# Fused attention and expert layer: where the maxima matmuls, the block table and the expert blocks sit in a step

**Profiler page.** How to read it: one execution, slowest core, us unless ns; L and a number is a source line. 1 busy time by engine, 2 the same in 40 slices (tenths; PEclk the granted TensorE clock), 3 DMA queues, 4 the chain that set the end, 5 groups by cost and what they waited for, 6 DMA issues and landing times.

```text
span 3971.3 us, 69418 instructions
## 1 busy us (share of the span) xinstructions
PE 3518.8 (89%) x20095; PEld 2538.4 (64%) x20095; DVE 2716.5 (68%) x8353; ACT 2228.7 (56%) x5364; POOL 1510.7 (38%) x1794
## 2 busy tenths in 40 slices
PE   2329999999999999999999999999999999999660
PEld 1215666677766777677766776677767776777450
DVE  6866666666677777777776777777777777667333
ACT  1124555556556666566656666666656665666442
POOL 0010222212133435344443445353534444343547
PEclk6658999999999999999999999999999999999655
DMA  6633344233322222122212221222212221222351
GB/s 220 231 97 133 132 146 159 84 117 116 98 88 61 81 72 63 45 76 76 76 32 75 77 72 45 62 80 73 62 45 76 76 76 33 76 79 77 102 154 35
DMA packets 275378, 355.37 MB, mean 89 GB/s; under 512 B 91900, under 2 KB 256268, under 8 KB 273164
## 3 DMA queue, kind: packets, MB, share of 16 engines
q1 hardware_dynamic: 232952, 251.75, 21.7%
q0 software_dynamic: 33792, 51.97, 4.5%
q10 hardware_dynamic: 8256, 47.22, 3.0%
HBM read 278.60 MB, written 185.43 MB: 117 GB/s over the span
## 4 chain that ended last, share of the span: by engine, by line
PE 72%; DVE 11%; issue 5%; ACT 3%; POOL 2%; DMA 1%; SPq 0%; ACTq 0%; DVEq 0%; POOLq 0%
PE turned L1235 24%; PE tops L1202 13%; PE scores L1225 10%; PE scores L1226 10%; DVE maxima L1488 4%; PE ps_block L1295 3%; PE ps_block L1286 2%; PE tops L1244 2%; PE tops L1209 2%; PE ps_block L1278 2%; PE turned L1268 1%; DVE query L1479 1%; POOL probs L952 1%; PE turned L1176 1%; PE turned L1251 1%
## 5 line engine op out<-in xcount | busy, mean ns | idle before, releaser
L992 ACT ACTIVATE probs<-scores 128x384 f32<-128x384 f32 x2904 | 1380.1, 490 | 934.5 <-PE scores L1226 851.4
L1488 DVE TENSOR_REDUCE maxima<-tops 128x1 f32<-128x512 f32 x2112 | 1387.6, 686 | 533.8 <-PE tops L1202 511.3
L1225 PE MATMUL scores<-query,keys 100*128 100x384 f32 x2904 | 1038.7, 358 | 0.0
L1235 PE MATMUL turned<-probs,values 128*64 128x384 f32 x5808 | 1022.7, 491 | 0.0
L1202 PE MATMUL tops<-keys,next_q 100*128 100x512 f32 (+1 forms) x2376 | 975.4, 424 | 52.1 <-DVE maxima L1488 44.3
L1226 PE MATMUL scores<-query,keys 128*128 128x384 f32 x2904 | 989.1, 341 | 0.0
L886 POOL DMA_INDIRECT expert_rows<-split,places x528 | 520.1, 985 | 886.7 <-DVE split L1527 688.7
L1235 PEld LDWEIGHTS turned<-probs,values 128*64 128x64 f32 x5808 | 405.1, 137 | 475.5 <-issue 444.7
L1226 PEld LDWEIGHTS scores<-query,keys 128*128 128x128 f32 x2904 | 551.6, 190 | 102.4 <-issue 0.3
L1202 PEld LDWEIGHTS tops<-keys,next_q 100*128 100x128 f32 x2376 | 443.2, 191 | 226.1 <-DVE maxima L1488 146.4
L1225 PEld LDWEIGHTS scores<-query,keys 100*128 100x128 f32 x2904 | 555.9, 191 | 17.5 <-issue 17.1
(11 more groups left out here) (175 smaller groups left out, 3876.9 us busy)
## 6 DMA issues: line engine op xcount, KB each, us to landing
w_in<-expert_weights SPq DMA_DIRECT2D x336, 192.5 KB
rows_in<-expert_rows SPq DMA_DIRECT2D x336, 128.0 KB
expert_out<-rows_out SPq DMA_DIRECT2D x384, 64.0 KB
keys<-expert_weights ACTq DMA_DIRECT2D x48, 192.5 KB
expert_rows<-split,places POOLq DMA_INDIRECT x528
out<-result SPq DMA_DIRECT2D x88, 96.0 KB
fetched<-expert_out,places POOLq DMA_INDIRECT x462
probs<-expert_rows SPq DMA_DIRECT2D x48, 128.0 KB, 2.5
```

The costliest lines, as they stand in the source:

```text
L992: nc.scalar.activation(probs[:, i, :], scores[t % SCORES][:, 0:CHUNK], ACT.Exp).then_inc(S["p_done"], 1)
L1225: nc.tensor.matmul(to, keys1[0:E1, cols], query1[0:E1, at], start=True, stop=False)
L1235: mm = nc.tensor.matmul(acc[i * CH:(i + 1) * CH, 0:CHUNK], values[:, p, t, :], probs[:, t % P_SLOTS, :], start=(u == 0), stop=(t >= TILES ...
L1488: ins = nc.vector.tensor_reduce(maxima[:, t, j:j + 1], tops[k % 2][:, :], AX.X, ALU.max)
```

**Starting point.**

| | before |
|---|---|
| time, median of 3 (us) | 3975.45 (3975.12 to 3977.31) |
| profiled execution: its time, its span (us) | 3973.39, 3971.3 |
| TensorE matmul busy, share of the span | 3518.8 us, 89% |
| VectorE busy | 2716.5 us, 68% |
| ScalarE busy | 2228.7 us, 56% |
| GpSimd busy | 1510.7 us, 38% |
| chain that ended last | TensorE 72%, VectorE 11%, issue 5%, ScalarE 3% |

**Task.**

```python
h = _L0_tok_ref(x, ...)                    # batch norm, depthwise conv, linear
h = jnp.concatenate([h, txt], axis=1)      # (8, 4224, 64)
h = h + _L0_attn_ref(_layernorm(h), ...)
h = h + _L0_ffn_ref(_layernorm(h), ...)

def _L0_attn_ref(x, Wq, bq, Wk, bk, Wv, bv, beta):
    ...
    attn = jnp.einsum('bse,bte->bst', Q, K) / sqrt_d
    ...
        bias = bias + beta[n] * jnp.cos(two_pi * absdiff / T)
    scores = jax.nn.softmax(attn + bias[None, :, :], axis=-1)
    return jnp.einsum('bst,bte->bse', scores, V)

def _L0_ffn_ref(x, gate_w, gate_b, w1, b1, w2, b2, gamma, beta):
    ...
    topk_vals, topk_idx = jax.lax.top_k(x @ gate_w + gate_b, K)      # K = 2 of 16 experts
    topk_w = jax.nn.softmax(topk_vals, axis=-1)
    h = jax.nn.relu(jnp.einsum('bsh,ehf->bsef', x, w1) + b1)
    expert_out = jnp.einsum('bsef,efh->bseh', h, w2) + b2
    sel = jnp.take_along_axis(expert_out, topk_idx[:, :, :, None], axis=2)
    y = x + jnp.sum(topk_w[..., None] * sel, axis=2)
    return (y - mu) / jnp.sqrt(var + EPS) * gamma + beta
```

**Change tried.** Six of the 25 maxima matmuls are issued between the weighing matmuls (two in each part) in place of among the scores, and VectorE's other work of a step is reordered to match; the choice of the two best experts is cut in two. The block table, made in one piece at the end of a step, is made in three pieces between the maxima of the following step. The expert blocks of batches 0 to 5 spread over eleven steps in place of nine, two of them in the first step; so the final mixing of a batch begins two steps later, and the tail has 24 chunks in place of 22. The rank matmuls of a later tile go out as one matmul with a broadcast operand, three in place of six.

```diff
@@ -613,13 +613,16 @@
 
 
         CUTS = (0, 12, 24, TILES)
-        TOPS_AT = (2, 3, 4, 5, 6, 7, 9, 10, 11, 12, 13, 14, 16, 17, 18, 20, 21, 22, 24, 25, 26, 27, 29, 30, 31)
-        assert len(TOPS_AT) == MAXES
-        LAST_TOP = [sum(1 for t in TOPS_AT if t < cut) - 1 for cut in CUTS[1:]]
+        TOPS_AT = ((2, 4, 5, 7, 8, 10, 11), (13, 14, 16, 17, 19, 20, 22), (25, 26, 28, 29, 31))
+        TOPS_WITH = ((1, 3), (1, 3), (0, 2))
+        assert sum(len(tiles) + len(units) for tiles, units in zip(TOPS_AT, TOPS_WITH)) == MAXES
+        FIRST_TOP = [0, 9, 18]
+        SCORED = [first + len(tiles) for first, tiles in zip(FIRST_TOP, TOPS_AT)]
+        TOP_OF = {t: first + i for first, tiles in zip(FIRST_TOP, TOPS_AT) for i, t in enumerate(tiles)}
         SPLIT_AT, LOGITS_AT, RANK_AT = CUTS[1] - 1, CUTS[1] + 2, TILES - 1
         KEYS_AT, RATIO_AT = CUTS[2] + 1, CUTS[2] + 2
         X_OPS, Z_OPS, CHOOSE_OPS, PLACE_OPS, TABLE_OPS, MIX_OPS = 7, 7, 16, 5, 13, 13
-        GAPPED, MASKED, MIXED = 9, 13, 2 * NT
+        RANKED, GAPPED, MASKED, MIXED = 5, 9, 13, 2 * NT
         FULL = [P, NT, EXPERTS]
 
 
@@ -630,21 +633,23 @@
             return m - 2 if 2 <= m <= STEPS + 1 else None
 
         def table_batch(m):
-            b, c = divmod(m - 2 - (CHUNKS - 1), CHUNKS)
+            b, c = divmod(m - 2 - CHUNKS, CHUNKS)
             return b if c == 0 and 0 <= b < BATCH - 1 else None
 
         def first_step(b):
             return b * CHUNKS + CHUNKS + 2 if b < BATCH - 1 else STEPS + 2
 
         def block_steps(b):
-            return CHUNKS - 2
+            return CHUNKS if b < BATCH - 2 else CHUNKS - 2
+
+        FIRST_BLOCKS = 2
 
         def blocks_at(m):
 
             for b in range(BATCH):
                 k, of = m - first_step(b), block_steps(b)
                 if 0 <= k < of:
-                    cut = [b * TB + round(i * TB / of) for i in range(of + 1)]
+                    cut = [b * TB] + [b * TB + FIRST_BLOCKS + round(i * (TB - FIRST_BLOCKS) / (of - 1)) for i in range(of)]
                     return range(cut[k], cut[k + 1])
             return range(0)
 
@@ -652,10 +657,10 @@
             b, c = divmod(m - first_step(0) - block_steps(0), CHUNKS)
             return b * CHUNKS + c if 0 <= b < BATCH - 2 and m < STEPS else None
 
-        C_TAIL = (BATCH - 2) * CHUNKS
-        assert c_chunk(STEPS - 1) == C_TAIL - 1
+        C_TAIL = c_chunk(STEPS - 1) + 1
         LAST = (BATCH - 1) * TB
-        TAIL_STEPS = 2 * CHUNKS + 2
+        C_STEPS = STEPS - C_TAIL
+        TAIL_STEPS = C_STEPS + 2
         DRAIN = 2
 
 
@@ -664,13 +669,13 @@
             return range(cut[i], cut[i + 1]) if i < CHUNKS else range(0)
 
         def tail_chunk(i):
-            return C_TAIL + i if 0 <= i < 2 * CHUNKS else None
+            return C_TAIL + i if 0 <= i < C_STEPS else None
 
         def spots(m):
 
 
             ks = blocks_at(m)
-            start = 14 if any(first_step(b) == m for b in range(BATCH)) else 0
+            start = 21 if any(first_step(b) == m for b in range(BATCH)) else 0
             at = {}
             for i in range(3 * len(ks)):
                 t = start + int((i + 0.5) * (TILES - start) / (3 * len(ks)))
@@ -776,7 +781,11 @@
                 if j == 0 and b < 2:
                     sp.wait_ge(scratch.y_cleared[b], 16 * scratch.PARTS)
                 if j == 0 and b >= 2:
-                    sp.wait_ge(S["fetched"], (b - 1) * CHUNKS * GATHERS)
+                    sp.wait_ge(S["fetched"], min((b - 1) * CHUNKS, C_TAIL) * GATHERS)
+                    late = max(0, (b - 1) * CHUNKS - C_TAIL)
+                    for s in range(2):
+                        if (late + 1 - s) // 2:
+                            sp.wait_ge(S[f"fetched_tail{s}"], (late + 1 - s) // 2 * GATHERS)
                 sp.wait_ge(S["out_ready"], k + 1)
                 sp.dma_start(scratch.y[b % 2][ds(row_of(k), BLOCK)].rearrange("(p s) c -> p s c", s=HALVES),
                              rows_out[:, k % 2]).then_inc(S[f"rows_stored{k % 2}"], 16)
@@ -801,6 +810,8 @@
                     scratch.clear(sp, d["nothing"], scratch.y[0], m, scratch.PARTS, scratch.y_cleared[0])
                 elif m < 2 * scratch.PARTS:
                     scratch.clear(sp, d["nothing"], scratch.y[1], m - scratch.PARTS, scratch.PARTS, scratch.y_cleared[1])
+                if table_batch(m) is not None:
+                    first_loads(table_batch(m))
                 for k in blocks_at(m):
                     if (k + LOADS) // TB == k // TB:
                         load_rows(k + LOADS)
@@ -808,8 +819,6 @@
                     keep(k)
                 if m >= 1 and c_chunk(m - 1) is not None:
                     store(c_chunk(m - 1))
-                if table_batch(m) is not None:
-                    first_loads(table_batch(m))
 
             def load_tail_rows(q):
                 if q >= TAIL_LOADS:
@@ -1264,9 +1273,10 @@
                 nc.tensor.matmul(misc[:, 0:(NT + 1) * EXPERTS], before[:, 0, :],
                                  chosen[:].rearrange("p t e -> p (t e)"), start=True, stop=False, skip_group_check=True)
                 for t in range(NT):
-                    for to in range(t + 1, NT + 1):
-                        mm = nc.tensor.matmul(misc[:, to * EXPERTS:(to + 1) * EXPERTS], before[:, 1, :],
-                                              chosen[:, t, :], start=False, stop=t == NT - 1, skip_group_check=True)
+                    later = NT - t
+                    mm = nc.tensor.matmul(misc[:, (t + 1) * EXPERTS:(NT + 1) * EXPERTS], before[:, 1, :],
+                                          chosen[:, t:t + 1, :].broadcast_to([P, later, EXPERTS]),
+                                          start=False, stop=t == NT - 1, skip_group_check=True)
                 mm.then_inc(S["ranked"], 1)
 
             def turn_block(k):
@@ -1327,10 +1337,10 @@
                     else:
                         pe.wait_ge(S["t_used"], n + CHUNKS)
                     queries(n + 1)
-                for a, z in zip(CUTS, CUTS[1:]):
+                for part, (a, z) in enumerate(zip(CUTS, CUTS[1:])):
                     for t in range(a, z):
-                        if t in TOPS_AT and nxt:
-                            top(n + 1, TOPS_AT.index(t))
+                        if t in TOP_OF and nxt:
+                            top(n + 1, TOP_OF[t])
                         score(n, t)
                         for what, k in spot.get(t, ()):
                             stage(what, k)
@@ -1347,8 +1357,10 @@
                                 if prep:
                                     pe.wait_ge(S["t_used"], n + CHUNKS + 1)
                                 rank(rc)
-                    for u in range(a // 2, (z + 1) // 2):
+                    for i, u in enumerate(range(a // 2, (z + 1) // 2)):
                         weigh(n, u)
+                        if i in TOPS_WITH[part] and nxt:
+                            top(n + 1, SCORED[part] + TOPS_WITH[part].index(i))
                     if prep and z == CUTS[2]:
                         if rc is not None:
                             pe.wait_ge(S["choose_dve"], rc * CHOOSE_OPS + 2)
@@ -1527,8 +1539,7 @@
                 nc.vector.tensor_tensor(split[:, n % 2, :, CH:2 * CH], z[:], split[:, n % 2, :, 0:CH].bitcast(F32),
                                         ALU.subtract).then_inc(S["z_low"], 1)
 
-            def choose(n):
-                at = n % RING
+            def best_two(n):
...
+            def choose(n):
+                link = linked("choose_dve", n * CHOOSE_OPS + RANKED)
...
@@ -1567,22 +1581,29 @@
...
-            def make_table(b):
+            rows = slice(0, TB)
+
+            def table_blocks(b):
...
+            def table_owners(b):
...
+            def table_rows(b):
...
+            TABLE_PART, TABLE_AT = (table_blocks, table_owners, table_rows), (2, 4, 8)
 
             def add_bias(k):
                 at = 2 * HIDDEN + CH
@@ -1657,33 +1680,41 @@
             shift_row(0)
             take_row(0)
 
+            def tops_up_to(t):
+                return sum(1 for at in TOP_OF if at <= t) + sum(len(units) for cut, units in zip(CUTS[1:], TOPS_WITH) if cut <= t)
+
             def step(n):
                 prep, nxt, spot = n + CHUNKS < STEPS, n + 1 < STEPS, spots(n)
                 zc, rc, cc, cp = z_chunk(n), r_chunk(n), c_chunk(n), c_chunk(n - 1)
-                biases = [(sum(1 for t in TOPS_AT if t <= at), k) for at in sorted(spot) for what, k in spot[at] if what == 2]
+                biases = [(max(1, tops_up_to(at)), k) for at in sorted(spot) for what, k in spot[at] if what == 2]
+                tb = table_batch(n)
                 for k in range(MAXES):
                     if nxt:
                         reduce(n + 1, k)
-                    if k == 2 and nxt:
+                    if k == 1 and nxt:
                         query_low(n + 1)
                     for at, which in biases:
-                        if max(1, min(at, MAXES)) == k + 1:
```

(33 more changed lines are left out.)

**Predicted.** TensorE was taken to bound the kernel where the change acts. Terms of -28, -55 and +24 gave about -59 us, of which 50 were taken as other waits would turn up: 3925 us, between 3885 and 3968.

**After the run.** Slower: a run takes 2.0% more time than it did.

| | before | after |
|---|---|---|
| time, median (us) | 3976.38 (3975.12 to 3980.37) | 4056.7 (4055.81 to 4058.09) |
| ratio to before | | 1.020 (95% interval 1.0187 to 1.0214) |
| span of the profiled execution (us) | 3971.3 | 4055.4 |
| from the first step's residual update to the last one's (87 steps, us) | 3353.3 | 3412.7 |
| from the last update to the end (us) | 264.3 | 284.7 |

The change made the kernel 2.0% slower. The update of the residual runs once in a step, so the times between its starts give the length of every step; some 60 us were added by the steps and 20 us by the tail. The weighing matmuls are as many as before, and take 115 us more.

A forecast was written before the change was run, and what follows sets the result against it.

The forecast's parts named there:

- -28 (rank matmuls): On the chain of each step, six small rank matmuls take 0.65 us; three remain, saving about 0.32 us, 87 times: 28 us.
- -55 (waits of TensorE for VectorE, ahead of the maxima matmuls and at the block table): Maxima weight loads wait 115 us in all for VectorE; moving six maxima and the table should recover half, some 55 us.
- +24 (tail): Behind the last block, one more chunk of gathers costs about 8 us; the last batch's delayed first store costs 15 us.
- The columns that TensorE streams stay the same otherwise: On TensorE, apart from the rank matmuls, streamed columns and the number of blocks stay the same; no cost was counted.
- the wait that was read for it (3.7 us at the longest): Longest VectorE wait of a maxima weight load, 3.7 us, taken to be the table computed in one go at step's end.
- The way to slower that was named: ScalarE paces scoring parts, which do not shrink while weighing parts grow by six matmuls; 3990 us with tail; slower 0.11.

**Why the prediction was wrong.**

The forecast was 3925 us, faster by 50; measured were 4056.7 us, 80 slower. The sum was -28 (rank matmuls), -55 (waits of TensorE for VectorE, ahead of the maxima matmuls and at the block table), +24 (tail), of which 50 were taken.

The cause of the slowdown is the move of six maxima matmuls in between the weighing matmuls. Done alone on the kernel before, it took the time from 3974.99 to 4126.41 us, a ratio of 1.0382 (1.0364 to 1.0399). The changed kernel with this move alone undone, VectorE's order included, took 3925.83 us, a ratio of 0.9874 (0.9857 to 0.989) to the kernel before. It is not that TensorE waits for VectorE's new order: in the 87 steps of the changed kernel it is idle for 23 us, against 36 with the move undone, but its matmuls, the same in number and kind, keep it busy for 3390 us in place of 3250. That the version without the move comes out at the very time of the forecast is chance: the forecast counted a gain of the move, which that version does not have.

The step of the prediction that failed was "The columns that TensorE streams stay the same otherwise", by which the move was priced at nothing. The columns do stay the same, but the cost lies at the change from one kind of matmul to the other. Weighing goes in pairs of 64 columns side by side; 24 of its matmuls in one run take 4.02 us, and the changed kernel cuts that run in three. A full-width maxima matmul between them loads its weights only once the pair in front is all but through, and then takes 0.43 us in place of 0.23, and each third of the cut run takes 1.44 us in place of 1.34. That is 0.35 us for a break; six breaks a step and 87 steps make about 180 us, an estimate from these rows. With the same two maxima matmuls of a part put behind each other, so that three breaks are left, the kernel took 3992.65 us, and the second of a pair cost 0.23 us as it does among scores. The larger part of the price, 0.20 us, could be read in the kernel before, at the end of a weighing part: there the first maxima matmul took 0.42 us, one among scores 0.23.

The gain in waits was there, but it was small. Alone on the kernel before the move cost 151 us, and inside the changed kernel 131 us (4056.7 less 3925.83), against breaks worth about 180: by this estimate it gave back 30 to 50 us. As idle time of TensorE 14 us of that can be seen; where the rest lies is not shown. What was missing in the sum was the term on the other side.

The table was worth more than the wait that was read for it (3.7 us at the longest). The 3.33 us in which TensorE stood still were followed by 3.4 us at a mean granted clock of 0.54, near the lower level of 1.2 GHz, which cost some 1.6 us more (a score matmul took 0.32 us there in place of 0.18). In the changed kernel both are gone; the step fell from 46.7 to 38.8 us, seven times, though some of that is only that three of its five expert blocks went to other steps. Cutting the table in pieces did not do it by itself: with the pieces kept and the move of the maxima matmuls undone TensorE still waited 1.9 to 2.5 us there, was granted 0.50 of its clock in the 3.4 us behind such a wait, and the step took 39.9 to 42.2 us.

The rank matmuls were read rightly: 0.31 us in place of 0.65. With the move undone a step without expert blocks takes 35.53 us, before 35.87; the difference of 0.34 us over 87 steps is some 29 us.

The tail was read rightly too: 284.7 us behind the last step's update in place of 264.3, 20 us where 24 were forecast, 12 of it a later start of the last gathers (15 were estimated) and 8.4 one chunk more. With the blocks over nine steps again it was 264.7 us.

The way to slower that was named, ScalarE pacing the scoring parts, had the right direction and the wrong cause. With the six matmuls still outside the scores, but two at a time ahead of each weighing run, the kernel took 3992.68 us, 64 less than the changed one. The 15 us by which that version stays above the kernel before are the longer tail (282.9 us in place of 264.3); its steps take 3353.0 us in sum, before 3353.3. What keeps it 67 us above the version with the move undone is VectorE: in the new order the choice of the two best experts stands between two reductions, the chain waits for it about 5 us in a step without blocks, and TensorE is idle for 95 us of the steps in place of 36. With all 25 back among the scores under that same new order the kernel still took 4049.33 us, and under the old order 3925.83: there VectorE's order alone is worth 123 us. So the place of the maxima matmuls and VectorE's order belong together; neither can be judged with the other one changed. The six matmuls between the weighing matmuls under VectorE's old order were not run, so how the 131 us divide between place and order is shown only by TensorE's busy and idle time.

**What to carry to other kernels.**

Work that is moved into a run of matmuls of another kind may not be free even when the columns are the same: look in the trace for the places where the two kinds meet already, and take the price from the first matmul behind the seam and from the first ones of the run that follows, once for each new seam. If such work has to go in, put it in one piece; here the second matmul of a piece paid nothing. Before a wait is booked as a gain, write down what the move does to the engine that sets the end, as well as what it does to the waits.

**What the runs showed of the hardware.**

A change from paired 64-column matmuls to a full-width one and back costs 0.35 us here, the same for one break a part and for two; the full-width weight load, hidden among matmuls of its own width, starts only as the pair in front ends (0.07 us before it, at 2007.68 us of the changed kernel). The weight load of unpaired 64-column transposes behind a pair comes as late (0.60 us of idle time ahead of it), and a change between f32r and plain f32 at full width delays no load (a plain f32 one at 2003.93 us of the changed kernel starts together with the f32r matmul in front).

After 3.33 us in which TensorE stood still it was granted 0.54 of its clock in the 3.4 us that followed, and a score matmul on the chain took 0.32 us in place of 0.18, so the wait cost about half as much again behind it as by itself (an estimate, some 1.6 us in 3.4). In the version with the move undone a shorter wait of 2.54 us was followed by 3.4 us at 0.50.
